# Projection stage: four GpSimd split operations wait for the second normalisation, and the low half of the transposed input moves ahead of a residual

## The chip, the cores and the metric

The kernel runs on one core of one Trainium2 chip. The metric is the time of one execution on the device in microseconds (us). Three runs of the kernel before took 4063.47, 4063.53 and 4068.38 us; the median is 4063.53 us. The trace that is read here comes from a fourth execution, which took 4061.91 us.

The engines are TensorE (PE in the rows; its weight loads are PEld), VectorE (DVE), ScalarE (ACT), GpSimd (POOL) and SyncE (SP), which issues the DMAs here. Each runs its own list of instructions in order, and they meet only at semaphores.

## The reference

Input x is 4 x 2048 tokens of 256 float32 values. What is computed is a block of three residual steps:

```python
x = x + 0.5 * ffn(layernorm(x))        # 256 -> 1024 -> 256, tanh-gelu, scaled by a router gate
x = x + attention(layernorm(x))        # 16 heads of 16, rotary positions, softmax over 2048 keys
x = x + 0.5 * ffn(layernorm(x))        # the same weights as the first
```

The gate is the sum of the two largest router probabilities after they have been divided by their own sum. Layernorm has no weights; its epsilon is 1e-5.

## The kernel before

Three stages follow each other: projection (first feed-forward, second normalisation, queries, keys and values), attention, output (attention's projection and the second feed-forward). The change is in the projection stage alone, `project_phase`.

The stage works on 16 chunks of 512 tokens, each of four tiles of 128 tokens. `run` calls one `step(i)` per engine. In step i an engine works on three chunks at once:

- front, chunk i: the feed-forward. TensorE multiplies up in eight blocks (`pe_up`), ScalarE applies the gelu twice (`act_gelu`, once rounded into `hT_hi`, once in full into `hidden`), VectorE subtracts the two (`dve_gelu_lo`, line 320, into `hT_lo`), TensorE multiplies down per tile (`pe_down`), VectorE makes the residual per tile (`tile(t)`: lines 378, 382 and the statistics at line 198).
- back, chunk i-1: VectorE applies the second normalisation (`norm_apply` with `ln2`, line 211, from `y` into `x2n`, four instructions), TensorE transposes it (`transpose_tokens`, line 250), ScalarE and VectorE split it into a high and a low half (`take_hi`, line 256, and `take_lo`, line 262), TensorE multiplies to queries, keys and values (`qkv_tile`), VectorE adds the bias and the cosine product (`bias_tile`, lines 715 to 725), GpSimd does the rest of the rotation (`rope_tile`, lines 534 to 539), and TensorE turns it (`turn_tile`, line 606).
- ahead, chunk i+1: first normalisation (`next_apply`, line 211, from `x_in` into `xn`), its transposition (`turn_ahead`), its high half on ScalarE and its low half on VectorE (`xnT_hi`, `xnT_lo`), and the router's product.

Every matrix product is made of three products of rounded halves (`product`, line 192), so each operand is needed as a high and a low half.

The turned queries and keys are split into three bfloat16 parts. For tiles 0 and 1 of a chunk this happens in the same step, for tiles 2 and 3 in the next one ("late"): VectorE makes a rest (`rest_tile`, line 732), GpSimd rounds it (`second_part_late`, line 545) and subtracts (`last_part`, line 557). These are the four late operations on GpSimd, two for each tile. Behind them stands GpSimd's reciprocal root for the first normalisation (`norm_root`, lines 236 to 243, seven small instructions), and behind that the rotation.

The order is written out by hand per engine. On VectorE step i begins with the router, block 0 of `dve_gelu_lo`, a rest, block 1, the other rest, the four applications of `ln2`, blocks 2 to 4 with the next chunk's statistics between them, `take_lo` of `x2nT`, blocks 5 to 7, and then `bias_tile(0)`, `next_apply`, the gate, and the tiles. On TensorE the transposition of `x2n` stands behind up block 4; `turn_ahead` stands ahead of the third `qkv_tile`, and the turn of tile 0 waits for both halves of `xnT`, since it writes into the bank that they are read from:

```python
if t < 2 and ahead:
    pe.wait_ge(f.xn_lo_s, (i + 2) * KD)
```

Steps 2 to 14 have all parts (the loop is 2 to 13), step 15 has no ahead part, step 16 only back and late, step 17 only late.

Of the kernel before, what the change touches and what calls it, by code (L numbers as in the profile page):

```python
# [22 lines left out]
TT = CH // P  # L23
# [18 lines left out]
def wait(eng, sem, value):  # L42

    if not (isinstance(value, int) and value <= 0):
        eng.wait_ge(sem, value)
# [120 lines left out]
def norm_buffers(nc, phase, pre):  # L166
    sb, sem = allocators(nc, phase, pre)
    n = Buffers()
    n.stats = sb("stats", [P, TT, 6])
    n.moments = sb("moments", [P, TT, 2])  # L170
    n.fence = sb("fence", [P, 1])
    n.var = sb("var", [P, TT])
    n.guess = sb("guess", [P, TT])
    n.square = sb("square", [P, TT])
    n.product = sb("product", [P, TT])
    n.half = sb("half", [P, TT])
    n.factor = sb("factor", [P, TT])
    n.rstd = sb("rstd", [P, TT])
    n.stats_s = sem("stats_s")
    n.moments_s = sem("moments_s")  # L180
    n.root_step_s = sem("root_step_s")
    n.rstd_s = sem("rstd_s")
    n.normed_s = sem("normed_s")
    return n
# [33 lines left out]
def norm_constants(pool, f, consts_s):  # L218

    for k, value in enumerate((EPS, -0.5, 1.5, 1.0)):  # L220
        pool.memset(f.consts[:, k, :], value).then_inc(consts_s, 1)
    pool.wait_ge(consts_s, 4)
# [36 lines left out]
def take_lo(dve, f, dst, k, i, hi_s, lo_s):  # L259

    dve.wait_ge(hi_s, i * KD + k + 1)
    dve.tensor_tensor(dst[1][:, k, :], f.tr[k], dst[0][:, k, :].bitcast(F32), ALU.subtract).then_inc(lo_s, 1)  # L262
# [125 lines left out]
def project_phase(nc, phase, w, x, wqkv, bqkv, wo, bo, router, w1, b1, w2, b2, rope, ident, x2_dram, qk_dram, v_dram):  # L388
    sb, sem = allocators(nc, phase, "a_")
    f = ffn_buffers(nc, phase, "a_", w)  # L390
    ln2 = norm_buffers(nc, phase, "a_ln2_")
# [69 lines left out]
    def run(eng, step):  # L461


        step(-1, ahead=True, load=True)
        step(0, front=True, ahead=True, load=True)
        step(1, front=True, back=True, ahead=True, load=True)
        with eng.Fori(2, CHUNKS - 2) as i:
            step(i, front=True, back=True, late=True, ahead=True, load=True)
        step(CHUNKS - 2, front=True, back=True, late=True, ahead=True)
        step(CHUNKS - 1, front=True, back=True, late=True)  # L470
        step(CHUNKS, back=True, late=True)
        step(CHUNKS + 1, late=True)

    with nc.Block() as block:
# [45 lines left out]
        @block.gpsimd  # L520
        def _(pool):
            norm_constants(pool, f, consts_s)
            pool.memset(v_sb[:, :, :, :], 1.0).then_inc(consts_s, 1)

            def rope_tile(j, t):
                n = j * TT + t
                src = qk[:, t % 2, :, :]
                sin_low = rope_sb[:, t, 1:2, 0:HD // 2].to_broadcast([P, HQK, HD // 2])
                sin_high = rope_sb[:, t, 1:2, HD // 2:HD].to_broadcast([P, HQK, HD // 2])
                pool.wait_ge(qk_biased_s, n + 1)  # L530
                if t == 0:
                    pool.wait_ge(rope_loaded_s, (j + 1) * 16)
                wait(pool, roped_s, n)
                pool.tensor_tensor(qk_sin[:, :, 0:HD // 2], src[:, :, HD // 2:HD], sin_low, ALU.mult).then_inc(rope_step_s, 1)
                pool.tensor_tensor(qk_sin[:, :, HD // 2:HD], src[:, :, 0:HD // 2], sin_high, ALU.mult).then_inc(rope_step_s, 1)
                pool.wait_ge(rope_step_s, 2 * n + 2)
                pool.wait_ge(cos_s, n + 1)
                wait(pool, roped_t_s, n - 1)
                pool.tensor_tensor(qk_rot[:, t % 2, :], qk_cos[:, t % 2, :, :].rearrange("p h d -> p (h d)"),
                                   qk_sin[:, :, :].rearrange("p h d -> p (h d)"), ALU.add).then_inc(roped_s, 1)  # L540

            def second_part_late(j, t):

                pool.wait_ge(rest_s, j * TT + t + 1)
                pool.tensor_tensor(parts[:, 1, :, t * P:(t + 1) * P], rest[:, t % 2, :, :],
                                   w.consts[:, 3, 0:1].unsqueeze(2).to_broadcast([P, 4, P]), ALU.mult).then_inc(part1_late_s, 1)

            def last_part(j, t):

                n = j * TT + t  # L550
                if t < 2:
                    pool.wait_ge(part1_s, j * 2 + t + 1)
                else:
                    pool.wait_ge(part1_late_s, j * 2 + t - 1)
                if t == 0:
                    wait(pool, parts_out_s, j * 16)
                pool.tensor_tensor(parts[:, 2, :, t * P:(t + 1) * P], rest[:, t % 2, :, :],
                                   parts[:, 1, :, t * P:(t + 1) * P], ALU.subtract).then_inc(part2_s, 1)

            def step(i, front=False, back=False, late=False, ahead=False, load=False):  # L560
                if late:
                    for t in (TT - 2, TT - 1):
                        second_part_late(i - 2, t)
                        last_part(i - 2, t)
                if ahead:
                    norm_root(pool, f, f.ln1, i + 1)
                if back:
                    for t in range(TT):
                        rope_tile(i - 1, t)
                        if t >= 2:  # L570
                            last_part(i - 1, t - 2)
                if front:
                    norm_root(pool, f, ln2, i)
            run(pool, step)
# [135 lines left out]
        def _(dve):  # L710
# [36 lines left out]
            def step(i, front=False, back=False, late=False, ahead=False, load=False):  # L747
                j = i - 1
                if front:
                    dve_router(dve, f, i)  # L750
                if isinstance(i, int) and i == 0:
                    dve_split(dve, W2)
                for b in range(5):
                    if front:
                        dve_gelu_lo(dve, f, i, b)
                    if late and b < 2:
                        rest_tile(j - 1, TT - 2 + b)
                    if back and b == 1:
                        wait(dve, x2_t_s, j)
                        for t in range(TT):  # L760
                            norm_apply(dve, ln2, f.y, x2n, j, t)
                    if ahead and b == 2:
                        next_stats(i)
                    if ahead and b == 3:
                        norm_moments(dve, f.ln1, i + 1)
                if isinstance(i, int) and i == -1:
                    dve_split(dve, ROUTER)
                    dve_split(dve, W1)
                    dve.wait_ge(biases_s, 4 * 16)
                if back:  # L770
                    wait(dve, qkv_s, j * TT)
                    for k in range(KD):
                        take_lo(dve, f, x2nT, k, j, x2_hi_s, x2_lo_s)
                for b in range(5, FB):
                    if front:
                        dve_gelu_lo(dve, f, i, b)
                if back:
                    bias_tile(j, 0)
                for t in range(TT):
                    if ahead:  # L780
                        next_apply(i, t)
                if front:
                    dve_gate(dve, f, i)
                    dve.wait_ge(f.res_loaded_s, (i + 1) * 16)
                    wait(dve, x2_out_s, i * 16)

                def tile(t):
                    if front:
                        dve_residual(dve, f, i, t, f.x_res)
                        dve.wait_ge(f.y_ready_s, i * TT + t + 1)  # L790
                        norm_stats(dve, ln2, f.y, t)
                tile(0)
                if back:
                    bias_tile(j, 1)
                tile(1)
                if ahead:
                    for k in range(KD):
                        take_lo(dve, f, f.xnT, k, i + 1, f.xn_hi_s, f.xn_lo_s)
                if back:
                    bias_tile(j, 2)  # L800
                tile(2)
                if back:
                    rest_tile(j, 0)
                    bias_tile(j, 3)
                    rest_tile(j, 1)
                tile(3)
                if front:
                    norm_moments(dve, ln2, i)
                if isinstance(i, int) and i == 0:
                    dve_split(dve, WQKV)  # L810
                    dve_split(dve, WO)
# [596 lines left out]
```

## Time and profile before

| | |
|---|---|
| median of three runs | 4063.53 us |
| the profiled execution's own time | 4061.91 us |
| its span (first to last instruction) | 4059.1 us |
| TensorE busy in the span | 3863.0 us (95%) |
| VectorE busy | 3504.8 us (86%) |
| ScalarE busy | 2581.4 us (64%) |
| GpSimd busy | 568.0 us (14%) |
| projection stage, 0 to 718 us: TensorE, VectorE, GpSimd busy | 615.78, 575.83, 409.62 us |

How to read it: busy times are averages over three stages with different limits, so the projection stage is read by itself. A timeline row gives start, length, engine, line, operation, the tile written and the tiles read; in square brackets stands how long the engine had been idle before it, and which instruction let it go. Matmuls are pipelined: the start of the next one, not the end of the last, tells how fast they follow each other.

### The profile page before, as it was taken

The page shows a single profiled execution, that of the slowest core. Times are in us where ns is not written, and L with a number is a line of the kernel's source. Part 1 is how long each engine was busy: PE and PEld are TensorE (multiplying, and loading weights), DVE is VectorE, ACT ScalarE, POOL GpSimd, SP SyncE. Part 2 cuts the span into 40 slices and gives each one's busy share as a digit, 9 for nine tenths or more (in the row PEclk, how much of TensorE's full clock was granted, in tenths as well). Part 3 has the DMA queues.
Part 4 walks back from the last instruction along what each step waited for, and adds up shares of the span by engine and source line. Part 5 has one row for each costly group of instructions (what it writes and reads, how often), then busy time and mean ns, then how long its engine had stood idle before and what let it go on. Part 6 is the DMA issues. An engine that isn't in the chain of part 4 may idle for free. (4 is left out here: it accounts for less than half of the span.)

```text
span 4059.1 us, 119823 instructions
## 1 busy us (share of the span) xinstructions
PE 3863.0 (95%) x48128; PEld 2222.9 (55%) x48128; DVE 3504.8 (86%) x6453; ACT 2581.4 (64%) x3018; POOL 568.0 (14%) x971
## 2 busy tenths in 40 slices
PE   7998997699999999999999999999999999799999
PEld 6777776144444444444444444444444444388888
DVE  6888887699999999999999999999999999267775
ACT  4444442077777777777777777777777777555444
POOL 3566666200000000000000000000000000011111
PEclk9999998599999999999999999999999999899999
DMA  2333232421111111111111111111111000121121
GB/s 97 105 101 104 95 115 80 72 42 33 31 36 33 32 34 31 36 33 32 34 31 36 33 32 35 31 36 33 32 35 31 23 18 10 40 71 64 62 67 37
DMA packets 160140, 196.05 MB, mean 48 GB/s; under 512 B 22304, under 2 KB 122272, under 8 KB 159776
## 3 DMA queue, kind: packets, MB, share of 16 engines
q1 hardware_dynamic: 159776, 190.31, 17.8%
q8 instruction: 337, 5.52, 0.6%
q14 instruction: 27, 0.22, 0.0%
HBM read 113.98 MB, written 75.50 MB: 47 GB/s over the span
## 5 line engine op out<-in xcount | busy, mean ns | idle before, releaser
L1139 DVE TENSOR_REDUCE b_maxes<-b_banks 128x1 f32<-128x512 f32 x4096 | 2550.5, 683 | 178.3 <-PE b_banks L1012 66.3
L1112 ACT ACTIVATE b_probs<-b_banks 128x1024 f32<-128x1024 f32 x2048 | 1984.2, 1021 | 771.8 <-PE b_banks L1069 766.1
L1012 PE MATMUL b_banks<-b_k_stack,b_q_stack 96*32 96x512 bf16 x16384 | 1496.5, 385 | 56.7 <-DMA b_k_stack<-qk_dram 40.4
L1069 PE MATMUL b_banks<-b_q_stack,b_k_stack 99*32 99x512 bf16 x16384 | 1271.1, 380 | 2.3 <-ACT b_probs L1112 2.3
L1029 PE MATMUL b_banks<-b_probs,b_v 128*32 128x512 f32 x8192 | 1072.9, 593 | 0.6 <-ACT b_probs L1112 0.6
L1012 PEld LDWEIGHTS b_banks<-b_k_stack,b_q_stack 96*32 96x32 bf16 x16384 | 485.1, 95 | 931.9 <-issue 376.5
L1069 PEld LDWEIGHTS b_banks<-b_q_stack,b_k_stack 99*32 99x32 bf16 x16384 | 488.9, 97 | 405.5 <-ACT b_probs L1112 21.7
L990 POOL TENSOR_TENSOR b_shift_parts<-b_shift,b_one 128x16 bf16<-128x16 f32 x64 | 14.2, 222 | 2629.2 <-DVE b_shift L1142 2629.2
L1029 PEld LDWEIGHTS b_banks<-b_probs,b_v 128*32 128x32 f32 x8192 | 273.6, 111 | 182.6 <-ACT b_probs L1112 1.6
L192 PE MATMUL a_banks<-w_w_hi,a_hT_hi 128*128 128x256 f32 x512 | 147.2, 288 | 4.4 <-DVE a_hT_lo L320 4.1
L192 PE MATMUL c_banks<-w_w_hi,c_hT_hi 128*128 128x256 f32 x512 | 146.3, 286 | 2.1 <-issue 2.1
L192 PE MATMUL c_banks<-w_w_lo,c_hT_hi 128*128 128x256 f32 x512 | 145.0, 283 | 0.0
L192 PE MATMUL c_banks<-w_w_hi,c_hT_lo 128*128 128x256 f32 x512 | 145.0, 283 | 0.0
L192 PE MATMUL a_banks<-w_w_hi,a_hT_lo 128*128 128x256 f32 x512 | 144.3, 282 | 0.0
L192 PE MATMUL a_banks<-w_w_lo,a_hT_hi 128*128 128x256 f32 x512 | 144.1, 281 | 0.0
L320 DVE TENSOR_TENSOR c_hT_lo<-c_hidden,c_hT_hi 128x512 fp32r<-128x512 f32 x128 | 88.4, 691 | 62.1 <-ACT c_hidden L313 62.1
L256 ACT ACTIVATE c_xnT_hi<-c_banks 128x512 fp32r<-128x512 f32 x32 | 17.4, 596 | 178.9 <-PE c_banks L250 178.9
L311 ACT ACTIVATE a_hT_hi<-a_banks,w_b 128x512 fp32r<-128x512 f32 x128 | 88.2, 689 | 57.3 <-PE a_banks L192 52.0
L192 PE MATMUL a_banks<-a_xnT_hi,w_w_hi 128*128 128x512 f32 x256 | 110.0, 430 | 2.7 <-DVE a_top L341 1.4
L311 ACT ACTIVATE c_hT_hi<-c_banks,w_b 128x512 fp32r<-128x512 f32 x128 | 87.8, 686 | 37.9 <-PE c_banks L192 33.5
L320 DVE TENSOR_TENSOR a_hT_lo<-a_hidden,a_hT_hi 128x512 fp32r<-128x512 f32 x128 | 87.1, 683 | 26.5 <-ACT a_hidden L313 25.0
L192 PE MATMUL c_banks<-c_xnT_hi,w_w_hi 128*128 128x512 f32 x256 | 108.2, 423 | 0.2 <-ACT c_hidden L313 0.2
(171 smaller groups left out, 4179.4 us busy)
## 6 DMA issues: line engine op xcount, KB each, us to landing
qk_dram<-a_parts SPq DMA_DIRECT2D x16, 1536.0 KB, 5.9
b_q_stack<-qk_dram SPq DMA_DIRECT2D x96, 256.0 KB, 4.2
b_k_stack<-qk_dram SPq DMA_DIRECT2D x96, 256.0 KB, 4.2
v_dram<-a_v_sb SPq DMA_DIRECT2D x16, 1024.0 KB, 4.3
b_v<-v_dram SPq DMA_DIRECT2D x64, 256.0 KB, 4.0
ctx_dram<-b_ctx_sb SPq DMA_DIRECT2D x64, 256.0 KB, 3.1
c_raw<-ctx_dram SPq DMA_DIRECT2D x16, 1024.0 KB, 5.1
b_q_stack<-b_shift_t SPq DMA_DIRECT2D x768, 1.0 KB
```

The source lines that it names most:

```text
L192: last = pe.matmul(out, left(a, k), right(b, k), start=(n == 0), stop=(n == 3 * blocks - 1))
L256: act.activation(dst[0][:, k, :], f.tr[k], ACT.Copy).then_inc(sem, 1)
L311: act.activation(f.hT[0][:, b, :], f.up[b % 2], ACT.Gelu_apprx_tanh, bias=f.b1[:, b:b + 1]).then_inc(f.h_hi_s, 1)
L320: dve.tensor_tensor(f.hT[1][:, b, :], f.hidden[:, b % 2, :], f.hT[0][:, b, :].bitcast(F32), ALU.subtract).then_inc(f.h_lo_s, 1)
L990: pool.tensor_tensor(shift_parts[:, 0 * PAIRS:1 * PAIRS], shift[:, :], one[:, :], ALU.mult).then_inc(split_s, 1)
L1012: last = pe.matmul(bank_of(place)[VW * c:VW * (c + 1), :], q_stack[0:SR, qat + VW * c:qat + VW * (c + 1)], k_stack[0:SR, kat:kat + CH], st ...
L1029: last = pe.matmul(acc[VW * j:VW * (j + 1), :], v_sb[:, kb, j, :], probs[:, kb % 2, j, :], start=(kb == 0), stop=(kb == KB - 1))
L1069: last = pe.matmul(banks[VW * c:VW * (c + 1), j, :], k_stack[:, kat + VW * c:kat + VW * (c + 1)], q_stack[:, qat:qat + CH], start=True, st ...
L1112: act.activation(probs[:, kb % 2, 2 * half:2 * half + 2, :], banks[:, 2 * half:2 * half + 2, :], ACT.Exp, scale=SCORE_SCALE).then_inc(exp_ ...
L1139: dve.reduce_max(maxes[:, pair, piece:piece + 1], bank_of(place), axis=X).then_inc(freed_s, 1)
```

## The change

On GpSimd, where a step has both a late and a back part (steps 2 to 16), a wait is put ahead of the four late operations, until all four applications of the second normalisation of chunk i-1 have been made. On VectorE the two instructions that make the low half of `xnT` are moved from behind the residual of tile 1 to ahead of it. Nothing else is changed; no instruction is added but the wait's own.

```diff
             def step(i, front=False, back=False, late=False, ahead=False, load=False):
                 if late:
+                    if back:
+                        pool.wait_ge(ln2.normed_s, i * TT)
                     for t in (TT - 2, TT - 1):
                         second_part_late(i - 2, t)
                         last_part(i - 2, t)
...
                 tile(0)
                 if back:
                     bias_tile(j, 1)
-                tile(1)
                 if ahead:
                     for k in range(KD):
                         take_lo(dve, f, f.xnT, k, i + 1, f.xn_hi_s, f.xn_lo_s)
+                tile(1)
                 if back:
                     bias_tile(j, 2)
```

GpSimd at the start of the loop's body, before: the four late operations (a_parts) stand first and wait for VectorE's rests alone.

```order
L467 ISA
L545 TENSOR_TENSOR a_parts<-a_rest,w_consts 128x4x128 [waits a_rest_ready]
L554 ISA
L557 TENSOR_TENSOR a_parts<-a_rest,a_parts 128x4x128 [waits a_part1_late]
L544 REGISTER_ALU
L545 TENSOR_TENSOR a_parts<-a_rest,w_consts 128x4x128 [waits a_rest_ready]
L236 ISA
L241 TENSOR_TENSOR a_ln_var<-a_ln_moments,w_consts 128x4 [waits a_ln1_normed_s,a_ln1_moments_s]
```

The same place after the change.

```order
L467 ISA
L544 ISA [waits a_ln2_normed_s]
L545 TENSOR_TENSOR a_parts<-a_rest,w_consts 128x4x128 [waits a_rest_ready]
L554 ISA
L557 TENSOR_TENSOR a_parts<-a_rest,a_parts 128x4x128 [waits a_part1_late]
L544 REGISTER_ALU
L545 TENSOR_TENSOR a_parts<-a_rest,w_consts 128x4x128 [waits a_rest_ready]
L236 ISA
L241 TENSOR_TENSOR a_ln_var<-a_ln_moments,w_consts 128x4 [waits a_ln1_normed_s,a_ln1_moments_s]
```

One wait has come ahead of the first late operation; the other three and the first normalisation's root stand behind it as they did.

VectorE in the loop's body, before: from the cosine product of tile 1 (a_qk_cos) over the residual of tile 1 (a_ffn_out, a_y, a_ln_stats) and the low half (a_xnT_lo) to the bias of tile 2 (a_qk).

```order
L725 TENSOR_TENSOR a_qk_cos<-a_qk,a_rope_sb 128x512
L377 REGISTER_ALU
L378 TENSOR_TENSOR a_ffn_out<-a_banks,w_b 128x256
L382 SCALAR_TENSOR_TENSOR a_y<-a_ffn_out,a_gate_half,a_x_res 128x256
L198 BN_STATS a_ln_stats<-a_y 128x6
L261 ISA
L262 TENSOR_TENSOR a_xnT_lo<-a_banks,a_xnT_hi 128x512
L261 REGISTER_ALU
L262 TENSOR_TENSOR a_xnT_lo<-a_banks,a_xnT_hi 128x512
L713 REGISTER_ALU
L715 TENSOR_TENSOR a_qk<-a_banks,a_bqkv 128x512
```

The same place after the change.

```order
L727 TENSOR_TENSOR a_qk_cos<-a_qk,a_rope_sb 128x512
L261 ISA
L262 TENSOR_TENSOR a_xnT_lo<-a_banks,a_xnT_hi 128x512
L261 REGISTER_ALU
L262 TENSOR_TENSOR a_xnT_lo<-a_banks,a_xnT_hi 128x512
L377 REGISTER_ALU
L378 TENSOR_TENSOR a_ffn_out<-a_banks,w_b 128x256
L382 SCALAR_TENSOR_TENSOR a_y<-a_ffn_out,a_gate_half,a_x_res 128x256
L198 BN_STATS a_ln_stats<-a_y 128x6
L715 REGISTER_ALU
L717 TENSOR_TENSOR a_qk<-a_banks,a_bqkv 128x512
```

The two instructions of the low half have changed places with the three of the residual.

## Rows read from the trace of the kernel before

**Rows 1.** Waits of TensorE, 0 to 700 us: us in total, times, longest.

```profile
PE a_banks L250 <- DVE a_x2n L211: 41.0, 15, 7.8
PE a_banks L606 <- DVE a_xnT_lo L262: 15.7, 14, 1.1
```

**Rows 2.** Busy time by stretch: one step of the loop; columns in the first row.

```profile
core 0: us, PE busy (x) PEld busy (x) DVE busy (x) ACT busy (x) POOL busy (x), PEclk, DMA share, GB/s
283.00:324.50 41.50, 37.73 (x237) 32.55 (x236) 36.07 (x76) 19.18 (x31) 25.48 (x32) 1.00 0.31 103
```

**Rows 3.** Timeline of TensorE in that step: start, length, instruction, [idle before].

```profile
307.47 0.39 PE L192 MATMUL a_banks<-a_xnT_hi,w_w_lo 128*128 128x512 f32 x1
310.27 1.09 PE L250 MATMUL a_banks<-w_ident,a_x2n 128*128 128x128 f32 x8 [2.41 <-DVE a_x2n L211]
...
315.60 0.39 PE L192 MATMUL a_banks<-a_wqkv_hi,a_x2nT_hi 128*128 128x512 f32 x1
```

**Rows 4.** Timeline of VectorE, the same stretch: second normalisation and behind it.

```profile
305.53 4.68 DVE L211 TENSOR_SCALAR a_x2n<-a_y,a_ln_moments,a_ln_rstd 128x256 f32<-128x256 f32 x4
...
310.74 1.39 DVE L198 BATCH_NORM_STATS2 a_ln_stats<-a_x_in 128x6 f32<-128x256 f32 x4
```

**Rows 5.** Timeline of GpSimd: first and last late operation, root of the first normalisation.

```profile
305.50 1.04 POOL L545 TENSOR_TENSOR a_parts<-a_rest,w_consts 128x512 bf16<-128x512 f32 x1
...
308.91 1.15 POOL L557 TENSOR_TENSOR a_parts<-a_rest,a_parts 128x512 bf16<-128x512 f32 x1
313.15 0.56 POOL L241 TENSOR_TENSOR a_ln_var<-a_ln_moments,w_consts 128x4 f32<-128x4 f32 x1 [3.08 <-DVE a_ln_moments L206]
...
316.87 0.20 POOL L243 TENSOR_TENSOR a_ln_rstd<-a_ln_guess,a_ln_factor 128x4 f32<-128x4 f32 x1
318.90 0.73 POOL L534 TENSOR_TENSOR a_qk_sin<-a_qk,a_rope_sb 128x256 f32<-128x256 f32 x1 [1.83 <-DVE a_qk L715]
```

**Rows 6.** Line 211, both normalisations: nanoseconds min/median/max of an application.

```profile
L211 DVE TENSOR_SCALAR a_x2n<-a_y,a_ln_moments,a_ln_rstd x64: 406/1156/1331, 58.5 to 680.0; 128x256 f32<-128x256 f32 x64
```

**Rows 7.** Groups by line, VectorE, 90 to 680 us: low half of gelu, residual.

```profile
L320 DVE TENSOR_TENSOR a_hT_lo<-a_hidden,a_hT_hi 128x512 fp32r<-128x512 f32 x112 | 76.3, 682 | 21.8 <-ACT a_hidden L313 20.4
...
L382 DVE SCALAR_TENSOR_TENSOR a_y<-a_ffn_out,a_gate_half,a_x_res 128x256 f32<-128x256 f32 x57 | 41.1, 720 | 3.0
```

**Rows 8.** Timeline of VectorE further on: cosine product, first normalisation.

```profile
318.92 1.25 DVE L725 TENSOR_TENSOR a_qk_cos<-a_qk,a_rope_sb 128x512 f32<-128x512 f32 x1
320.10 2.91 DVE L211 TENSOR_SCALAR a_xn<-a_x_in,a_ln_moments,a_ln_rstd 128x256 f32<-128x256 f32 x4
```

**Rows 9.** Timeline of VectorE at the residual of tile 1.

```profile
327.96 0.41 DVE L378 TENSOR_TENSOR a_ffn_out<-a_banks,w_b 128x256 f32<-128x256 f32 x1
328.41 0.50 DVE L382 SCALAR_TENSOR_TENSOR a_y<-a_ffn_out,a_gate_half,a_x_res 128x256 f32<-128x256 f32 x1
...
329.29 1.27 DVE L262 TENSOR_TENSOR a_xnT_lo<-a_banks,a_xnT_hi 128x512 fp32r<-128x512 f32 x2
...
334.16 0.42 DVE L378 TENSOR_TENSOR a_ffn_out<-a_banks,w_b 128x256 f32<-128x256 f32 x1 [1.65 <-PE a_banks L192]
```

**Rows 10.** Busy time by stretch, up block 5 to down, two steps; columns as in rows 2.

```profile
226.10:235.20 9.10, 8.93 (x39) 7.25 (x39) 6.69 (x18) 6.53 (x10) 3.04 (x7) 0.81 0.51 173
268.90:276.70 7.80, 7.62 (x39) 6.06 (x39) 6.64 (x18) 6.57 (x10) 3.45 (x7) 1.00 0.59 202
```

**Rows 11.** Timeline of TensorE: last matmul of the third qkv tile, the turn.

```profile
329.22 0.28 PE L192 MATMUL a_banks<-a_wqkv_hi,a_x2nT_lo 128*128 128x256 f32 x1
330.62 0.66 PE L606 MATMUL a_banks<-w_ident,a_qk_rot 128*128 128x128 f32 x4 [1.12 <-DVE a_xnT_lo L262]
```

**Rows 12.** Timeline of ScalarE: the high half of xnT.

```profile
327.00 1.09 ACT L256 ACTIVATE a_xnT_hi<-a_banks 128x512 fp32r<-128x512 f32 x2 [8.39 <-PE a_banks L250]
```

**Rows 13.** Timeline of VectorE in step 16.

```profile
676.75 4.54 DVE L211 TENSOR_SCALAR a_x2n<-a_y,a_ln_moments,a_ln_rstd 128x256 f32<-128x256 f32 x4 [1.74 <-POOL a_ln_rstd L243]
```

**Rows 14.** Timeline of TensorE in step 16.

```profile
681.43 1.94 PE L250 MATMUL a_banks<-w_ident,a_x2n 128*128 128x128 f32 x8 [7.78 <-DVE a_x2n L211]
```

## The prediction

> **What bounds the kernel now.** The projection stage is the only one touched, so I read first who waits for whom there. TensorE's waits [rows 1] name two that recur: 41.0 us in 15 times for the second normalisation `x2n`, the longest 7.8, and 15.7 us in 14 times for `xnT_lo`. Without the longest, the first is 33.2 us in 14 steps, 2.37 each; the second is 1.12 each. Then the stretch of one step, 41.5 us [rows 2]: TensorE is busy for 37.73 of them, VectorE 36.07, GpSimd 25.48. 37.73 and the two waits make 41.2, so TensorE sets the pace and those two waits are nearly all it loses. A microsecond of them that goes is a microsecond of the step, as long as VectorE, with 5.4 us to spare, keeps up.
>
> Third, the timelines, for the cause. TensorE's last matmul of up block 4 starts at 307.47, 0.39 long; the transposition of `x2n` follows only at 310.27 [rows 3]. VectorE's four applications start at 305.53 and take 4.68 us [rows 4]. GpSimd's four late operations begin at 305.50, and the last, begun at 308.91, takes 1.15 [rows 5]: both quartets cover the same time. An application has a median of 1156 ns and a minimum of 406 [rows 6]. The slow ones are those beside GpSimd.
>
> **Part 1: the wait on GpSimd.** It adds one instruction per step and removes none; it moves four operations behind the applications. Four at 0.41 take 1.6 us, so they end at 307.2 instead of 310.2. TensorE is through with block 4 at 307.86, so its 2.4 us wait is covered by its own work, with 0.6 to spare. That is the gain at this place: 2.37 a step.
>
> The collision isn't removed, however, it is moved on: behind the applications VectorE has `hT_lo`, four statistics, `hT_lo`, the moments, `hT_lo` and the two low halves of `x2nT`. `hT_lo` is an operation with two operands in SBUF, 0.68 long in the mean [rows 7] and never beside a late operation before. Nearest is the cosine product, of the same shape, 1.25 us beside GpSimd's sine products [rows 5, 8]. So one `hT_lo` costs between 0 and 0.57 more. Undisturbed, the row of work is 3 x 0.68 + 1.39 (statistics [rows 4]) + 0.5 (the moments, five instructions on a few elements; an estimate, set against 1.39 for four statistics of 256 elements) + 1.27 (two low halves, as those of `xnT` [rows 9]) = 5.2, so `x2nT_lo` is there at 312.4. With all three disturbed it is there at 314.1. TensorE needs it 5.33 us behind the start of the transposition (310.27 to 315.60 [rows 3]), which is 313.2 if that starts at 307.9. So between nothing and 0.9 us comes back as a wait at the first `qkv_tile`; the part is worth between 1.4 and 2.4. I take 2.0, nearer the upper end, since the last of the three finds GpSimd nearly done. Fourteen steps (2 to 15): 28.0, ends 20 and 33.
>
> The Trainium skill, "SBUF — State Buffer", section "Who interferes with whom", speaks against part 1: a VectorE instruction with two SBUF inputs contends with a GpSimd one that reads SBUF, and whichever issues second blocks for the whole instruction. By it each `hT_lo` would wait for a whole late operation, the low halves would be ready at about 313.8, part 1 would be worth 1.75 a step and the whole sum 3.5 us less. The trace agrees that they contend, but not on the price: four applications at 0.41 behind four late operations would take 6.2 us by it, and took 4.68 [rows 4].
>
> What stands behind the wait on GpSimd: the late operations, the root of the first normalisation, the rotation. They end at 310.06 now. From 307.2 they need the same 4.6, plus three interruptions by `hT_lo` of up to 0.68, and end between 311.8 and 313.9. The root ends at 317.07 today, 7.0 after the late operations, of which GpSimd waits 3.08 for the moments [rows 5]; without that wait it needs 3.9, so it ends between 315.7 and 317.8. VectorE wants it for the first normalisation, today at 320.10 [rows 8], and 2.0 to 2.4 earlier afterwards, at 317.7 to 318.1. So it still comes in time, but 3.0 us of cover have become 0 to 2. The parts' store on SyncE leaves up to 3.9 us later, and nothing of its queue behind it (the next load of x, waiting for the first normalisation) is due before that.
>
> **The clock.** In the stretch from 226.1 the same 39 matmuls took 9.1 us at a granted clock of 0.81, against 7.8 at 1.00 in the step after [rows 10]. It falls to its lower level (1.2 GHz) right behind the 2.4 us stop for `x2n`. Three of the 14 steps show this (those from 226.1, 393.4 and 560.8). Without the stop I expect it not to fall: 3 x 1.3 = 3.9, bounds 0 and 3.9.
>
> **Part 2: `xnT_lo` ahead of the residual.** The third qkv tile's last matmul starts at 329.22 and the turn at 330.62, 1.12 after its end [rows 11]; it waits for `xnT_lo`, 329.29 and 1.27 long, which stands behind the residual of tile 1, begun at 327.96 [rows 9]. ScalarE's high halves start at 327.00 and take 1.09 for both [rows 12], so they are done at 328.09, and `xnT_lo` can run from 327.96 to 329.23. The turn is then free. 1.12 x 14 = 15.7, no more than 18 if the hidden start of the turn counts too.
>
> The residual of tile 1 comes 1.27 later. Its sum is needed only by the fourth down product, behind a turn, a down and a qkv tile. But its second instruction, 0.50 now and 0.72 in the mean [rows 7, 9], now falls on GpSimd's rotation. By the cosine product that costs up to 0.57, and the same again at tile 2. VectorE's idle 1.65 ahead of tile 2 [rows 9] shrinks by 1.12 as TensorE comes earlier; what is left, 0.5, and a like gap ahead of tile 3 cover it.
>
> **Step 16** has no up blocks to hide anything. VectorE's applications there take 4.54 us from 676.75 [rows 13], and TensorE has stood for 7.78 [rows 14]. 1.6 instead of 4.54 would give 2.9, and everything to the end of the stage follows it: 2.9.
>
> **Sum.** 28.0 + 15.7 + 3.9 + 2.9 = 50.5. The profiled execution took 4061.9, so 4011.4; the median of the runs is 1.6 above it, so I say 4013. With the ends of the terms the likeliest case runs from 4063.5 - 58 = 4005 to 4063.5 - 36 = 4027.
>
> **Rivals.**
>
> *The stall moves whole.* GpSimd's quartet, once begun, could keep VectorE out to its end, and `hT_lo` of block 2, on which ScalarE and so up block 6 wait, would come 4.6 late. Then part 1 and the clock give nothing in steps 2 to 15; left are 15.7 + 2.9, so 4045. For it: GpSimd's late operations take 1.04 to 1.15 beside VectorE, not longer [rows 5]. Against: during those four the applications did proceed, one for each.
>
> *VectorE becomes the bound.* With 38 us a step and both residuals disturbed by 0.57, and the cosine products as slow as now, its work behind the first qkv tile could outlast TensorE's. Price: up to what part 2 gave, 15.7, so 4029. For it: 36.07 less 3.1 for the applications and with up to 1.7 for the three `hT_lo` is 34.7, of 38 instead of 41.5. Against: the idle time above.
>
> *Slower: the root comes late.* This is the wait's own danger. The root stands behind the four late operations, and `xnT_lo` now holds up the residual of tile 1 and the bias of tile 2 if the first normalisation is late. If each of the four late and seven root operations lost a whole `hT_lo` (0.68), the root would end at 307.2 + 4.6 + 3.9 + 7.5 = 323.2, while VectorE wants it at 317.8: 5.4 late against 3.1 gained, 2.3 x 13 = 30 us slower, less the 2.9 of step 16: 4090. It decides from 3.1 us late on. Against: VectorE has only three `hT_lo` before the root and three beside it, and the root shared its time with those already.
>
> *The wait is met too early* and holds nothing back. The count is that of the chunk applied in the same step, so I see no way to that; it would leave part 2, 4048.
>
> **How the numbers follow.** The forecast 0.78; the stall moved whole 0.09; VectorE the bound 0.08; the root late 0.03; the wait idle 0.02. The range is from 4004 to 4036: it takes in the likeliest case, VectorE as the bound, and half a return of part 1, and leaves out the rest. About 0.2% (8 us) is what a measurement of this kernel tells from no change. All cases but the late root are faster by more than that; a root that is late by about the gain would be the same. Faster 0.95, same 0.02, slower 0.03.
>
> **What would show it.** Right: the four applications take under 2 us; TensorE's wait for `x2n` is gone from steps 2 to 15 and under 6 us in step 16; the wait for `xnT_lo` is gone; a step takes 37.5 to 38.5 us; the late operations stand beside `hT_lo`, which is slower for blocks 2 to 4; no clock of 0.81 in the loop. Wrong: a new wait of TensorE for `x2nT_lo` above 1 us, or for a_hidden at block 6; VectorE waiting for the root at the first normalisation; no idle left on VectorE ahead of tiles 2 and 3.

## The result, and the profile after

The changed kernel takes 3999.32 us (median of four runs, 3997.95 to 4002.31), the kernel before beside it 4065.95 (4063.47 to 4070.76). The ratio is 0.9834, 95% interval 0.9819 to 0.985: 66.6 us less by the medians. The forecast was 4013 and the range 4004 to 4036, so the gain was larger than the range allowed. The profiled execution took 3997.95 us; its span is 63.7 us shorter than that of before.

The page's first lines: the span, and the busy time of two engines. TensorE is busy for 12 us less and VectorE for 29 (3863.0 and 3504.8 before); the rest of TensorE's 63.7, 51 us, is waiting that went.

```profile
span 3995.4 us, 119838 instructions
...
PE 3850.7 (96%) x48128; PEld 2213.3 (55%) x48128; DVE 3475.9 (87%) x6453; ACT 2579.0 (65%) x3018; POOL 579.9 (15%) x971
```

TensorE's waits in the projection stage, which answer to [rows 1]: total, times, longest.

```profile
PE a_banks L192 <- DVE a_v_sb L721: 5.2, 14, 1.2
PE a_banks L250 <- DVE a_x2n L211: 4.6, 1, 4.6
```

The wait for `x2n` is gone but for the one of step 16 (4.6 instead of 7.8), the one for `xnT_lo` is gone altogether, and a wait for the value bias is the largest left in the loop: 5.2 in 14 times, of which three in step 16 make 3.2 (the longest 1.2) and eleven in the loop 0.17 to 0.29 each.

One step, with the columns of [rows 2].

```profile
286.17:323.74 37.57, 37.30 (x236) 32.52 (x235) 34.04 (x77) 19.00 (x31) 26.37 (x33) 1.00 0.35 113
```

37.57 us instead of 41.50, with TensorE busy for 37.30. VectorE has 34.04, which leaves it 3.5.

The applications, with min/median/max as in [rows 6].

```profile
L211 DVE TENSOR_SCALAR a_x2n<-a_y,a_ln_moments,a_ln_rstd x64: 397/408/415, 58.7 to 619.7; 128x256 f32<-128x256 f32 x64
```

None is slow any more. Where the collision went is seen in VectorE's timeline of a step (start, length), which answers to [rows 4, 8], and in GpSimd's below it, which answers to [rows 5].

```profile
321.58 1.38 DVE L211 TENSOR_SCALAR a_x2n<-a_y,a_ln_moments,a_ln_rstd 128x256 f32<-128x256 f32 x4
322.87 0.69 DVE L320 TENSOR_TENSOR a_hT_lo<-a_hidden,a_hT_hi 128x512 fp32r<-128x512 f32 x1
323.48 1.40 DVE L198 BATCH_NORM_STATS2 a_ln_stats<-a_x_in 128x6 f32<-128x256 f32 x4
324.79 1.46 DVE L320 TENSOR_TENSOR a_hT_lo<-a_hidden,a_hT_hi 128x512 fp32r<-128x512 f32 x1
...
326.52 1.18 DVE L320 TENSOR_TENSOR a_hT_lo<-a_hidden,a_hT_hi 128x512 fp32r<-128x512 f32 x1
327.62 1.27 DVE L262 TENSOR_TENSOR a_x2nT_lo<-a_banks,a_x2nT_hi 128x512 fp32r<-128x512 f32 x2
...
333.60 2.76 DVE L211 TENSOR_SCALAR a_xn<-a_x_in,a_ln_moments,a_ln_rstd 128x256 f32<-128x256 f32 x4
```

```profile
323.14 1.31 POOL L545 TENSOR_TENSOR a_parts<-a_rest,w_consts 128x512 bf16<-128x512 f32 x1 [1.74 <-DVE a_x2n L211]
324.53 1.17 POOL L557 TENSOR_TENSOR a_parts<-a_rest,a_parts 128x512 bf16<-128x512 f32 x1
325.66 1.49 POOL L545 TENSOR_TENSOR a_parts<-a_rest,w_consts 128x512 bf16<-128x512 f32 x1
327.23 1.50 POOL L557 TENSOR_TENSOR a_parts<-a_rest,a_parts 128x512 bf16<-128x512 f32 x1
...
331.90 0.20 POOL L243 TENSOR_TENSOR a_ln_rstd<-a_ln_guess,a_ln_factor 128x4 f32<-128x4 f32 x1
```

The four applications take 1.38 instead of 4.68. The first `hT_lo` behind them gets away with 0.69, the second and third take 1.46 and 1.18 instead of 0.68; GpSimd's four have grown from 1.04 to 1.17 each to 1.31, 1.17, 1.49 and 1.50. `x2nT_lo` ends at 328.89. GpSimd's root ends at 332.1, and VectorE's first normalisation starts at 333.60, so the root is in time by 1.5.

TensorE in the same stretch, against [rows 3].

```profile
323.50 0.40 PE L192 MATMUL a_banks<-a_xnT_hi,w_w_lo 128*128 128x512 f32 x1
323.74 1.03 PE L250 MATMUL a_banks<-w_ident,a_x2n 128*128 128x128 f32 x8
...
329.01 0.46 PE L192 MATMUL a_banks<-a_wqkv_hi,a_x2nT_hi 128*128 128x512 f32 x1
```

The transposition starts 0.24 us behind the start of the last matmul of block 4, where it was 2.80. The first qkv matmul follows 5.27 later, where it was 5.33, at 329.01: `x2nT_lo` was there 0.12 us before.

The turn on TensorE, against [rows 11], and `xnT_lo`, the residual of tile 1 and the wait ahead of tile 2 on VectorE, against [rows 9].

```profile
342.57 0.28 PE L192 MATMUL a_banks<-a_wqkv_hi,a_x2nT_lo 128*128 128x256 f32 x1
342.69 0.62 PE L608 MATMUL a_banks<-w_ident,a_qk_rot 128*128 128x128 f32 x4
```

```profile
341.32 1.27 DVE L262 TENSOR_TENSOR a_xnT_lo<-a_banks,a_xnT_hi 128x512 fp32r<-128x512 f32 x2
...
342.96 0.67 DVE L382 SCALAR_TENSOR_TENSOR a_y<-a_ffn_out,a_gate_half,a_x_res 128x256 f32<-128x256 f32 x1
...
346.19 0.42 DVE L378 TENSOR_TENSOR a_ffn_out<-a_banks,w_b 128x256 f32<-128x256 f32 x1 [0.15 <-PE a_banks L192]
```

The turn starts 0.12 behind the last qkv matmul's start, where it was 1.40. The residual's second instruction takes 0.67 instead of 0.50, and VectorE's idle time ahead of tile 2 is 0.15 instead of 1.65.

The whole difference can be laid out along one landmark, the start of the transposition of `x2n` in each step (us):

| from, to | before | after | difference |
|---|---|---|---|
| step 1 to 2 | 40.93 | 37.18 | -3.75 |
| step 2 to 15, 13 steps | 542.72 | 488.28 | -54.44 |
| step 15 to 16 | 37.16 | 33.96 | -3.20 |
| step 16 to the last store of parts | 31.02 | 28.68 | -2.34 |
| sum | | | -63.73 |

### The profile page after: what moved, and what is told of

Its sections match the earlier page's. It is cut to its first block and busy times, and to the rows that moved or that the text cites. A ratio compares the mean times of both kernels' runs of the same rounds, so it can differ in the third digit from the quotient of the medians.

```text
span 3995.4 us, 119838 instructions
## 1 busy us (share of the span) xinstructions
PE 3850.7 (96%) x48128; PEld 2213.3 (55%) x48128; DVE 3475.9 (87%) x6453; ACT 2579.0 (65%) x3018; POOL 579.9 (15%) x971
## 5 line engine op out<-in xcount | busy, mean ns | idle before, releaser
L311 ACT ACTIVATE a_hT_hi<-a_banks,w_b 128x512 fp32r<-128x512 f32 x128 | 88.1, 689 | 50.5 <-PE a_banks L192 44.4
L320 DVE TENSOR_TENSOR a_hT_lo<-a_hidden,a_hT_hi 128x512 fp32r<-128x512 f32 x128 | 105.5, 834 | 13.8 <-ACT a_hidden L313 13.6
```

Of the source, the lines that this page charges most:

```text
L311: act.activation(f.hT[0][:, b, :], f.up[b % 2], ACT.Gelu_apprx_tanh, bias=f.b1[:, b:b + 1]).then_inc(f.h_hi_s, 1)
L320: dve.tensor_tensor(f.hT[1][:, b, :], f.hidden[:, b % 2, :], f.hT[0][:, b, :].bitcast(F32), ALU.subtract).then_inc(f.h_lo_s, 1)
```

## Experiments

The theory was that each part is worth its own stop of TensorE, counted from start to start of its matmuls (2.56 and 1.28 us in the step shown, 2.53 and 1.28 in the mean of 14), that nothing of part 1 comes back because the slower `hT_lo` are covered, and that the clock's lower level came with the stop. The rivals were that the parts need each other, that the collision still costs, and other causes for the clock.

**The wait alone.** `xnT_lo` stays where it was:

```diff
                 tile(0)
                 if back:
                     bias_tile(j, 1)
+                tile(1)
                 if ahead:
                     for k in range(KD):
                         take_lo(dve, f, f.xnT, k, i + 1, f.xn_hi_s, f.xn_lo_s)
-                tile(1)
```

> The kernel before with the wait on GpSimd alone; xnT_lo stays behind the residual of tile 1. Theory: the two parts are worth their own stops, each counted from start to start of TensorE's matmuls (2.58 and 1.28 us a step). Then this kernel is about 45 us faster than before (14 x 2.55, 4 for the steps at the lower clock, 5.5 in the tail), a step takes 38.9 us, TensorE's wait for x2n is gone from steps 2 to 15, the wait for xnT_lo stays at 1.1, and no step shows a granted clock of 0.81 behind the transposition of x2n. Rival 1: part 1 needs part 2, and alone its gain is swallowed at the turn: 25 us or less. Rival 2: the clock falls because of the burst of transfers that runs at the same time, and not because of the stop: some steps at the lower clock stay.

Measured: 4019.49 us against 4061.41, ratio 0.9894 (0.9878 to 0.9911), 42 us. TensorE's wait for `xnT_lo`, and one step:

```profile
PE a_banks L608 <- DVE a_xnT_lo L262: 15.8, 14, 1.1
```

```profile
295.56:334.42 38.86, 37.51 (x235) 32.49 (x234) 33.87 (x77) 19.00 (x31) 26.13 (x33) 1.00 0.33 110
```

The step is 38.86 us and all of the loop's steps are alike, from 38.84 to 39.02; none is at the lower clock, though each still has the stop of 1.1. Part 1 alone gives its 2.6 a step, and rivals 1 and 2 are out. Of the 3 us that are missing, 2 are in the tail, 30.78 and not 28.7; in this trace step 1, which has no wait yet, also starts its transposition 1.9 later than before (62.55 and 60.62).

**The move alone.** No wait on GpSimd:

```diff
                 if late:
-                    if back:
-                        pool.wait_ge(ln2.normed_s, i * TT)
                     for t in (TT - 2, TT - 1):
```

> The kernel before with xnT_lo ahead of the residual of tile 1 alone; no wait on GpSimd. Theory: 14 x 1.28 = 18 us faster than before; a step takes 40.2 us; the stop for x2n stays at 2.4 us in 14 steps and 7.8 in step 16, and so do some steps (two to four) at a granted clock near 0.81 behind it; the tail from the transposition of x2n in step 16 to the last store of parts stays at 31.0 us. Rival: VectorE becomes the bound behind the first qkv tile, and the gain is under 8 us.

Measured: 4050.36 us, ratio 0.9973 (0.9962 to 0.9985), 11 us instead of 18. TensorE's wait for `x2n`, and two steps in a row:

```profile
PE a_banks L250 <- DVE a_x2n L211: 41.2, 15, 7.8
```

```profile
222.40:262.50 40.10, 37.45 (x234) 32.47 (x234) 36.05 (x77) 19.19 (x31) 25.90 (x32) 1.00 0.32 106
262.50:304.20 41.70, 39.04 (x234) 33.90 (x234) 36.19 (x77) 19.23 (x31) 25.52 (x32) 0.96 0.31 102
```

An undisturbed step takes 40.1 us, 1.3 less than before, as expected. But every second step from 180.74 on, six in all, is 1.56 longer at a mean clock of 0.96; before there were three such steps at 1.3. These 5.4 us more, and 1.6 more between steps 15 and 16, are the 7 that were missing. Taken alone, the move loses more than a third of its gain to the clock, which it does not touch itself; behind the wait it brings 18.3 from step 1 to 15. (The spans, 4017.5 and 3995.4, differ by 22.1, but 2.1 of that lie in the tail and 1.7 ahead of step 1.)

**The wait moved further back**, to the low half of `x2nT`, for the rival of the late root:

```diff
                     if back:
-                        pool.wait_ge(ln2.normed_s, i * TT)
+                        pool.wait_ge(x2_lo_s, i * KD)
```

> The changed kernel, but GpSimd's four late operations wait for the low half of x2nT instead of the second normalisation's application, some 5.9 us later in the step. Theory: the root of the first normalisation stands behind them and becomes late. They start at 328.9 on the clock of the step shown of the changed kernel, take 4.5 us and up to 1.4 for meetings with hT_lo, the root 3.3 to 3.9 behind that, so 337 to 338.5, where VectorE wants it at 333.6: 3.5 to 5 us late, which the gate, the bias of tile 1 and the third qkv tile pass on to TensorE. A step takes 41 to 42.5 us, the kernel 4045 to 4065 us, and with TensorE stopping again, some steps at the lower clock come back, now behind the third stop. Rival: the cover between the first normalisation and the third qkv tile takes the lateness: under 4010 us.

Measured: 4051.3 us, ratio 0.9975 (0.9965 to 0.9984). VectorE at the first normalisation, TensorE's wait for the value bias, and two stretches (columns as in [rows 2]):

```profile
318.84 3.18 DVE L211 TENSOR_SCALAR a_xn<-a_x_in,a_ln_moments,a_ln_rstd 128x256 f32<-128x256 f32 x4 [2.65 <-POOL a_ln_rstd L243]
```

```profile
PE a_banks L192 <- DVE a_v_sb L721: 42.1, 16, 3.0
```

```profile
120.00:130.00 10.00, 10.00 (x63) 9.44 (x62) 8.09 (x14) 2.15 (x4) 5.96 (x6) 0.84 0.02 6
224.15:265.07 40.92, 37.45 (x235) 32.62 (x234) 33.58 (x77) 19.00 (x31) 25.68 (x32) 1.00 0.32 104
```

VectorE is idle for 2.65 until the root is there, and TensorE stands for 3.0 a step at the third qkv tile. The step is 40.95, 3.4 longer than the changed kernel's, and what is left of the gain over before is 10 us of 66. So the rival's mechanism is real, with a price a little under what I had worked out (2.65 late against 3.5 to 5, a step of 40.95 against 41 to 42.5); the change escapes it by the 1.5 us that the root is early. Some steps at the lower clock did come back, but few: of 13 steps with that stop the first two and the last are longer (42.4 to 43.3), the rest are at 1.00. The profiled execution is the shortest of the ten (4046.05 to 4056.80), so others may have had more of them; no trace shows those. The stretch from 120 to 130 also shows the lower clock with the DMA engines at 0.02, so it needs no burst of transfers at the same time.

**The late operations cut short**, which leaves two parts of the late tiles uncomputed (the edit also writes zeros into them in step 1, not printed here):

```diff
-                pool.tensor_tensor(parts[:, 1, :, t * P:(t + 1) * P], rest[:, t % 2, :, :],
-                                   w.consts[:, 3, 0:1].unsqueeze(2).to_broadcast([P, 4, P]), ALU.mult).then_inc(part1_late_s, 1)
+                pool.tensor_tensor(parts[:, 1, :, t * P:t * P + 4], rest[:, t % 2, :, 0:4],
+                                   w.consts[:, 3, 0:1].unsqueeze(2).to_broadcast([P, 4, 4]), ALU.mult).then_inc(part1_late_s, 1)
...
+                cols = P if t < 2 else 4
-                pool.tensor_tensor(parts[:, 2, :, t * P:(t + 1) * P], rest[:, t % 2, :, :],
-                                   parts[:, 1, :, t * P:(t + 1) * P], ALU.subtract).then_inc(part2_s, 1)
+                pool.tensor_tensor(parts[:, 2, :, t * P:t * P + cols], rest[:, t % 2, :, 0:cols],
+                                   parts[:, 1, :, t * P:t * P + cols], ALU.subtract).then_inc(part2_s, 1)
```

> The changed kernel with GpSimd's four late operations cut to 4 of 128 columns of each quarter, so that they cost next to nothing; two parts of the late tiles are not computed (one memset in step 1 fills them with zeros). Theory: what is left of the collision, hT_lo at 1.46 and 1.18 us, is covered, since the low half of x2nT is there 0.1 to 0.2 us before TensorE needs it: hT_lo comes back to 0.68, and the time stays within 4 us of the changed kernel, 62 to 70 us below before (the end of the stage may gain 2 to 3, having four shorter operations). Rival: the collision still costs 0.3 to 0.6 us a step, and this kernel is 5 to 9 us faster than the changed one in the loop, with steps of 37.0 to 37.3 us instead of 37.57.

Measured: 3994.04 us, ratio 0.9831 (0.9815 to 0.9848). One step, and VectorE's applications and low halves of `x2nT` ahead of it:

```profile
325.45:362.93 37.48, 37.24 (x236) 32.55 (x235) 32.82 (x77) 19.02 (x31) 22.69 (x33) 1.00 0.34 114
```

```profile
323.32 1.38 DVE L211 TENSOR_SCALAR a_x2n<-a_y,a_ln_moments,a_ln_rstd 128x256 f32<-128x256 f32 x4
...
328.05 1.29 DVE L262 TENSOR_TENSOR a_x2nT_lo<-a_banks,a_x2nT_hi 128x512 fp32r<-128x512 f32 x2
```

GpSimd's busy time is down by 3.7 us in the step and VectorE's by 1.2, and the step is 37.48 (the loop's others up to 37.65), against 37.57. `x2nT_lo` now ends 4.64 behind the applications instead of 5.93, and TensorE gains nothing by it: what is left of the collision is covered and costs nothing. Against the kernel before beside it this one gains 67.4 us, the changed one 66.6; from step 2 to 15 their traces have 488.06 and 488.28.

**No wait in step 16**, for the clock in the tail, with the changed kernel measured beside it:

```diff
-                    if back:
+                    if back and front:
                         pool.wait_ge(ln2.normed_s, i * TT)
```

> The changed kernel again, as the measure for the two runs beside it on the same chip: 3998 to 4002 us, 62 to 68 us below before.

> The changed kernel without the wait on GpSimd in step 16 alone, so that the applications there again run beside the late operations. Theory: TensorE's stop ahead of the transposition of x2n grows from 4.6 to 7.8 us (3.2 us), and the granted clock stays at its lower level for longer behind it, so that the tail from that transposition to the last store of parts is 31.0 us instead of 28.7 (2.3 us): 5.5 us slower than the changed kernel in all. Rival: the clock in the tail does not hang on the length of that stop: 3.2 us slower, with a tail of 28.7.

Measured: the changed kernel 3998.64 us, ratio 0.9839 (0.9826 to 0.9853); without the wait in step 16 4000.62, ratio 0.9844 (0.9831 to 0.9857). The wait for `x2n` without it, and the seven microseconds from 7 behind the transposition in step 16, first of this kernel and then of the changed one:

```profile
PE a_banks L250 <- DVE a_x2n L211: 7.8, 1, 7.8
```

```profile
632.00:639.00 7.00, 4.59 (x26) 3.75 (x25) 4.08 (x6) 0.00 (x0) 5.00 (x5) 1.00 0.00 0
```

```profile
628.00:635.00 7.00, 5.12 (x19) 4.07 (x17) 2.68 (x5) 0.00 (x0) 3.13 (x3) 0.59 0.44 147
```

The stop is 7.8 again and step 15 to 16 takes 37.17 instead of 33.96, 3.2 more; the medians differ by 2.0, with intervals that overlap. But the tail is 28.66 us with the long stop, and in this second execution of the changed kernel, with the short one, 30.68: there the clock stays low in the second seven (0.59), here it is back (1.00). The tail comes near these two lengths with either stop; my theory for it fell, and what decides between them isn't shown. The 2.3 us of it in the first table can't be put down to the change.

**A second wait of the same kind**: the rotation of tile 0 behind the first normalisation.

```diff
+                if back and ahead:
+                    pool.wait_ge(f.ln1.normed_s, (i + 2) * TT)
                 if back:
                     for t in range(TT):
                         rope_tile(i - 1, t)
```

> The changed kernel with a second wait of the same kind: GpSimd begins the rotation of tile 0 only when the four applications of the first normalisation are made, in steps that have one. Theory: these applications take 1.4 instead of 2.76 us and the cosine product of tile 0 0.68 instead of 1.26, so the bias of tile 1 comes 1.9 us earlier and the wait of the third qkv tile for it (0.17 to 0.29 us a step) goes: 2.5 to 3 us faster than the changed kernel. Rival 1: TensorE sets the pace and nothing moves, within 1 us. Rival 2: the rotation of tile 0 now meets the residual of tile 0 and the bias of tile 1, and gives the time back there: slower by up to 0.5 us a step, 7 us.

Measured: 3996.99 us, ratio 0.9838 (0.9825 to 0.9852); by the medians 1.65 us faster than the changed kernel, with intervals that overlap. VectorE's cosine product and first normalisation, and one step:

```profile
331.14 0.68 DVE L729 TENSOR_TENSOR a_qk_cos<-a_qk,a_rope_sb 128x512 f32<-128x512 f32 x1
331.74 1.38 DVE L211 TENSOR_SCALAR a_xn<-a_x_in,a_ln_moments,a_ln_rstd 128x256 f32<-128x256 f32 x4
```

```profile
322.46:359.79 37.33, 37.24 (x235) 32.59 (x234) 33.51 (x77) 18.91 (x31) 25.81 (x33) 1.00 0.35 114
```

They take 0.68 and 1.38 instead of 1.26 and 2.76, and the loop's steps are 37.30 to 37.38 instead of 37.5 to 37.8. From step 2 to 15 the trace has 485.24 us against 488.66 in the changed kernel run beside it: 3.4, a little more than the 2.5 to 3 expected, and too little for the timed runs to tell. TensorE's wait for the value bias is gone from the loop. By the trace both rivals are out.

## Why the prediction was wrong

The direction, the places and the mechanisms were right; two terms were too small, and one gain can't be put down to the change.

| term | forecast | the trace |
|---|---|---|
| part 1 | 14 x 2.0 = 28.0 | 14 x 2.53 = 35.4 |
| part 2 | 14 x 1.12 = 15.7 | 14 x 1.28 = 17.9 |
| clock | 3.9 | 3.9 (no step at 0.81 or 0.96 in the loop) |
| step 16 | 2.9 | 3.2 |
| tail | 0 | 2.3, not shown to be the change's |
| sum | 50.5 | 62.7 of 63.7 |

The 1.0 that is left lies between steps 1 and 15 and I can't place it.

The step that failed first is "between nothing and 0.9 us comes back as a wait at the first `qkv_tile`", of which I took 0.4. Nothing comes back. I had added up the row of work behind the applications from lengths, to 5.2 us undisturbed and 6.9 with three slower `hT_lo`. But consecutive operations of VectorE overlap a little, so the row is shorter; the trace of before already showed it, from the applications' end at 310.21 [rows 4] to the end of this line:

```profile
313.57 1.27 DVE L262 TENSOR_TENSOR a_x2nT_lo<-a_banks,a_x2nT_hi 128x512 fp32r<-128x512 f32 x2
```

That is 4.63, and 4.64 with the late operations cut short. After the change it is 5.93: two `hT_lo` cost 0.78 and 0.50 more (one of them more than the 0.57 that I allowed), and the first, which starts 0.27 ahead of GpSimd's first late operation, nothing. The applications too end 0.26 earlier than four times 0.41. So `x2nT_lo` is there 0.12 us before TensorE needs it. With three times 0.57 on the measured 4.63 it would have been 6.34, where TensorE needs it 6.05 behind the applications (322.96 to 329.01): 0.3 back, not 0.9 (an estimate). The run with the late operations cut short shows that the cover is complete.

The second is the size of a stop. I took the idle time ahead of an instruction, 2.37 and 1.12, which is counted from the end of the last matmul; when the stop goes, the next one starts before that end. From start to start it is 2.53 and 1.28 in the mean of 14 steps, 0.16 a step more in each. Over 14 steps the first error makes 5.2 and the second 4.4 us. I even named the second for part 2 ("no more than 18") and left it out of part 1, whose upper end of 33 was therefore too low.

The Trainium skill's rule ("SBUF — State Buffer", "Who interferes with whom") is borne out in kind for an instruction with two inputs in SBUF: `hT_lo` and GpSimd's operations lengthen each other, the four statistics beside them stay at 1.40. In size it is not: `x2nT_lo` came 5.9 us behind the applications. The 313.8 that I gave for a block of a whole instruction, 6.6 behind them, has no working; three blocks of 1.04 to 1.15 on top of 5.2 make 8.3 to 8.7 (an estimate), further off still. The section spells out that block for VectorE's two-port modes; of an instruction with two SBUF inputs it says that it contends.

The range failed on the same points. Its low end, 4004, is 4.7 above the median; the start-to-start count of part 1 would have moved it by 2.2, and it had no room for the tail's chance or for the spread of before's own median, which was 4065.95, 4061.41 and 4063.37 in three sets of runs.

Rivals: the stall did not move whole, since `hT_lo` and the late operations took turns. VectorE did not become the bound, though its idle time ahead of tile 2 fell to 0.15. The late root is real, 3.4 us a step when the wait stands 5.9 us later, and stays out here by 1.5.

## What to carry to other kernels

Where two engines slow each other down, look which of the two has slack, and hold that one back until the urgent group is through; then check by the timeline that what it collides with next has cover, and that what stands behind it in its queue is still in time. Count a stop from start to start of the pipelined engine, not as its idle time. Two small changes need not add up when one of them leaves a stop behind after which the clock falls.

## What the runs showed that I had not expected

The same stop of 2.4 us ahead of the transposition of `x2n` was followed by TensorE's lower clock in 3 of 14 steps before and in 7 with the move alone, every second one and step 15; a stop of 3.0 at another place in 3 of 13. In five kernels no stop of the loop was longer than 1.1, and no step of it had the lower clock, not even in the one with a stop of 1.1 in each step. So in these loops the lower clock came only with the longer stops, and not with every one; what decides among equal stops stays open. The pattern is regular: every fourth step before (from 226.03, 393.34 and 560.80), every second with the move alone. The Trainium skill, "TensorE: Matmul & The Clock Gate", "Part 1: The HAM clock gate", says that the monitor's window is free-running and doesn't reset when a kernel starts; a regular pattern would fit that, and no run here tests it. And the tail of the stage takes 28.7 us in one execution and 30.7 in another of the same kernel.
